# A live-key pick of two rounds and a whole-row round, expert folds read from PSUM, and a separate ring for scaled class rows

## The edit

Three things change. Two rounds instead of three are taken from the 16 parts (256 candidates), followed by one MAX8 over the whole row of 2,048, so that the sort runs over 264 columns; the smallest of the last eight tells whether live keys may be left over, and the slower branch first removes those eight from the row. The expert folds read one operand from PSUM: the biases are copied to a PSUM bank, the biased expert 0 is written to PSUM, and each operation is cut into thirds of 11 slots. GpSimd writes the rows scaled by the high part into a contiguous ring of six groups in the room that holds prepared weights earlier (so it first waits for the preparation and for the stores of zeros that read from there), and no longer in place.

```diff
@@ -41,7 +41,8 @@
 UPPER = 16
 FIXED = 6
 PARTS = 16
-TAKE = 24
+TAKE = 16
+PICKED = PARTS * TAKE + 8
 KEY0 = NODES // 2
 DEAD = -4.0e9
 LIVE = -1.0e8
@@ -209,7 +210,7 @@
         etmp = late[:, 3 * ECOL:4 * ECOL]
         gath = late[:, 0:CW * NF].rearrange("p (l f) -> p l f", f=NF)
         scans = gath
-        key = sb("key", [P, ECOL + PARTS * TAKE])
+        key = sb("key", [P, ECOL + 3 * P])
         tabs = sb("tabs", [P, 2 * ECOL])
         cls_tab = tabs[:, 0:ECOL]
         lkey_tab = tabs[:, ECOL:]
@@ -257,6 +258,7 @@
         prep_free = EXPERTS * SLOTS * H - RBLK * STEP_W // 2
         rank_steps = [spread_room[:, prep_free:EXPERTS * SLOTS * H], key[:, 0:RBLK * STEP_W // 2]]
         rank_steps = [a.bitcast(F16).rearrange("p (j x) -> p j x", x=STEP_W) for a in rank_steps]
+        hi_rows = spread_room[:, 0:LO_RING * RBLK * P // 2].bitcast(F16).rearrange("p (q j c) -> p q j c", q=LO_RING, j=RBLK)
         lo_rows = late[:, 0:6 * RBLK * P // 2].bitcast(F16).rearrange("p (q j c) -> p q j c", q=LO_RING, j=RBLK)
         rloc, khi, klo = (key[:, 1600 + i * RCOLS:1600 + (i + 1) * RCOLS] for i in range(3))
         base_keep, start64 = key[:, ECOL + P:ECOL + 2 * P], key[:, ECOL + 2 * P:ECOL + 3 * P]
@@ -458,6 +460,7 @@
         REST = NODES - FULL * SLOTS
         PART_OF = [slice(UPPER, SLOTS), slice(0, UPPER), slice(0, SLOTS)]
         HALVES = [slice(0, 16), slice(16, SLOTS)]
+        THIRDS = [slice(k, k + SLOTS // 3) for k in range(0, SLOTS, SLOTS // 3)]
         EIGHTS = [slice(k, min(k + 8, SLOTS)) for k in range(0, SLOTS, 8)]
         MAGIC = 12582912.0
         PREP_STEPS = 14
@@ -804,7 +807,7 @@
 
             pe.wait_ge(scaled_ok, g + 1)
             pe.wait_ge(pos_ok, g + 1)
-            route_group(pe, lambda j: first_row(g * RBLK + j), lo_rows[:, g % LO_RING], rank_steps[g % 2])
+            route_group(pe, lambda j: hi_rows[:, g % LO_RING, j, :], lo_rows[:, g % LO_RING], rank_steps[g % 2])
 
         def route_more_pe(pe):
 
@@ -935,23 +938,28 @@
             pool.tensor_scalar(lo, lo, 0.5, 0.0, ALU.mult, ALU.add)
             pool.drain()
 
-        def scale_rows(pool, hi_row, lo_rows_, c):
+        def scale_rows(pool, row, lo_rows_, hi_row, c):
 
             for j in range(RBLK):
-                pool.tensor_scalar(lo_rows_[:, j, :], hi_row(j), klo[:, c + j:c + j + 1], 0.0, ALU.mult, ALU.add)
+                pool.tensor_scalar(lo_rows_[:, j, :], row(j), klo[:, c + j:c + j + 1], 0.0, ALU.mult, ALU.add)
             pool.drain()
             for j in range(RBLK):
-                pool.tensor_scalar(hi_row(j), hi_row(j), khi[:, c + j:c + j + 1], 0.0, ALU.mult, ALU.add)
+                pool.tensor_scalar(hi_row(j), row(j), khi[:, c + j:c + j + 1], 0.0, ALU.mult, ALU.add)
             pool.drain().then_inc(scaled_ok, 1)
 
         def first_rows_pool(pool, g):
 
             if g == 0:
                 pool.wait_ge(cnt_ev, 1)
+                pool.wait_ge(prep_ev, PREP_STEPS)
+                pool.wait_ge(nt_st, 16)
+                pool.wait_ge(hsum_st, 16)
+                pool.wait_ge(pads_st, 16 * (EXPERTS + 1))
                 key_parts(pool, lkey_tab[:, 0:RCOLS], RCOLS)
             if g >= LO_RING:
                 pool.wait_ge(v_used, g - LO_RING + 1)
-            scale_rows(pool, lambda j: first_row(g * RBLK + j), lo_rows[:, g % LO_RING], g * RBLK)
+            scale_rows(pool, lambda j: first_row(g * RBLK + j), lo_rows[:, g % LO_RING],
+                       lambda j: hi_rows[:, g % LO_RING, j, :], g * RBLK)
 
         def route_more_pool(pool):
 
@@ -961,7 +969,7 @@
                     await_then_pass(pool, more_ok, i - (R_BIG - 1), pool_passed)
                     key_parts(pool, rloc[:, BIG:2 * BIG], BIG)
                     for q in range(BIG // RBLK):
-                        scale_rows(pool, lambda j: oh[:, q, j, :], lo_rows[:, q], q * RBLK)
+                        scale_rows(pool, lambda j: oh[:, q, j, :], lo_rows[:, q], lambda j: oh[:, q, j, :], q * RBLK)
 
         def chunk_pool(pool, t, first=False):
 
@@ -1092,7 +1100,9 @@
 
         def bounds_dve(v):
 
-            v.tensor_reduce(ecnt[:, 6:7], key[:, ECOL + TAKE - 1:ECOL + PARTS * TAKE:TAKE], axis=X, op=ALU.max)
+            v.max(key[:, ECOL + PARTS * TAKE:ECOL + PICKED], key[:, 0:ECOL])
+            v.drain()
+            v.tensor_copy(ecnt[:, 6:7], key[:, ECOL + PICKED - 1:ECOL + PICKED])
             v.drain().then_inc(ctl_mm, 1)
             score_weights(v)
             v.wait_ge(far_ok, 1)
@@ -1121,10 +1131,12 @@
         def extract_dve(v, nbig):
             more = nc.vector.value_load(ctl[0:1, 3:4], min_val=0, max_val=1)
             with v.If(more == 1):
-                order_dve(v, nbig, key[:, :])
+                v.match_replace(key[:, 0:ECOL], key[:, ECOL + PARTS * TAKE:ECOL + PICKED], key[:, 0:ECOL], 4 * DEAD)
+                v.drain()
+                order_dve(v, nbig, key[:, 0:ECOL + PICKED])
             with v.Else():
 
-                keys = key[:, ECOL:]
+                keys = key[:, ECOL:ECOL + PICKED]
                 for b in range(FIXED):
                     with v.If(nbig > b):
                         for q in range(BIG // 8):
@@ -1336,13 +1348,21 @@
         def fold_experts(v):
 
 
-            for e in range(EXPERTS):
-                v.tensor_tensor(ye[:, e], ye[:, e], mid(b2r[:, e, :], SLOTS), ALU.add)
-            v.drain()
+            bias = bank6[:, 256:512].rearrange("p (e h) -> p e h", e=EXPERTS)
+            first = wide[:, 0:SLOTS * H].rearrange("p (s h) -> p s h", h=H)
+            v.tensor_copy(bias, b2r[:, :, :])
+            v.drain()
+            for a in THIRDS:
+                v.tensor_tensor(first[:, a], ye[:, 0, a], mid(bias[:, 0, :], SLOTS // 3), ALU.add)
             for e in range(1, EXPERTS):
-                v.tensor_tensor(ye[:, e], ye[:, e], ye[:, 0], ALU.subtract)
-            v.drain()
-            v.tensor_tensor(ye[:, 0], ye[:, 0], h0[:, :, :], ALU.add)
+                for a in THIRDS:
+                    v.tensor_tensor(ye[:, e, a], ye[:, e, a], mid(bias[:, e, :], SLOTS // 3), ALU.add)
+            v.drain()
+            for e in range(1, EXPERTS):
+                for a in THIRDS:
+                    v.tensor_tensor(ye[:, e, a], ye[:, e, a], first[:, a], ALU.subtract)
+            for a in THIRDS:
+                v.tensor_tensor(ye[:, 0, a], first[:, a], h0[:, a, :], ALU.add)
             v.drain()
 
         def combine(v, i):
```

## The program it belongs to

```python
'edge_index': jax.random.randint(ks[6], (2, N_EDGES), 0, B * N, jnp.int32)   # N_EDGES = 262144, B * N = 16384
...
def _forward(x, edge_index, W_gat, att_src, att_dst, b_gat, ln_gamma, ln_beta, W1, b1, W2, b2):
    h = (x_flat @ W_gat).reshape(M, HEADS, NUM_EXPERTS)          # M = 4160
    src = jnp.concatenate([edge_index[0], loops])
    dst = jnp.concatenate([edge_index[1], loops])
    a_src = (h * att_src).sum(-1)
    a_dst = (h * att_dst).sum(-1)
    e = jax.nn.leaky_relu(a_src[src] + a_dst[dst], negative_slope=0.2)
    e_max = jax.ops.segment_max(e, dst, num_segments=M)
    ee = jnp.exp(e - e_max[dst])
    denom = jax.ops.segment_sum(ee, dst, num_segments=M)
    alpha = ee / (denom[dst] + 1e-16)
    msg = h[src] * alpha[:, :, None]
    agg = jax.ops.segment_sum(msg, dst, num_segments=M).reshape(M, HEADS * NUM_EXPERTS) + b_gat
    scores = _layernorm(agg, ln_gamma, ln_beta).reshape(M, HEADS, NUM_EXPERTS).mean(1)
    topk_s, topk_i = jax.lax.top_k(scores, TOP_K)                # TOP_K = 2
    w = jax.nn.softmax(topk_s, axis=-1)
    for ei in range(NUM_EXPERTS):
        g = jnp.where(topk_i == ei, w, 0.0).sum(-1)
        hh = jax.nn.gelu(x @ W1[ei] + b1[ei], approximate=False)
        out = out + g[..., None] * (hh @ W2[ei] + b2[ei])
```

## The kernel as it stood

| What | Value |
|---|---|
| the profiled execution, its time and its span | 574.89 us, 573.0 us |
| busy: VectorE, GpSimd, TensorE, ScalarE | 477.4, 371.0, 320.1, 245.6 us |
| chain that ended last: GpSimd's gathers (L921) | 29% of the span |
| the same chain: GpSimd's scaling (L944, L941) | 12% and 11% |
| scaling to the high rows (L944), 160 instructions | 82.3 us, mean 674 ns |
| scaling to the low rows (L941), 160 instructions | 70.2 us, mean 464 ns |
| GpSimd's longest wait: for the end of the class counts on TensorE (L771) | 67.0 us |
| TensorE's longest wait for GpSimd's scaled rows (L945 to L797) | 7.3 us, until 267.74 us |
| VectorE's last normalized rows before the node table (L906) | five instructions from 270.24 us, 2.63 us in all |
| first gather issued | at 285.89 us |
| VectorE's wait for the last gathers (L1596) | 16.9 us, until 507.67 us |

### Its profile

One profiled execution on the slowest core, in us unless ns is written; L12 is line 12 of the kernel. 1 busy time (PEld: TensorE's weight loads), 2 busy tenths in 40 slices (PEclk: granted clock), 3 DMA queues, 4 the chain that ended last, 5 costly groups with the idle time before them and its releaser, 6 DMA issues.

```text
span 573.0 us, 7940 instructions
## 1 busy us (share of the span) xinstructions
PE 320.1 (56%) x2164; PEld 258.9 (45%) x2164; DVE 477.4 (83%) x1579; ACT 245.6 (43%) x604; POOL 371.0 (65%) x549
## 2 busy tenths in 40 slices
PE   0596778785475665084899998897879100000000
PEld 0591668785465665074656565665757100000000
DVE  3997879869999999999779999999995699244886
ACT  0122220418685868555322228977892200000432
POOL 4060000499999999996077777777767778777710
PEclk9999657889596969577655555756786555555555
DMA  9600000030000000003153222222121583112011
GB/s 259 132 16 1 2 1 1 2 148 1 1 1 2 1 1 1 1 1 77 48 124 53 41 40 40 31 34 35 21 39 28 150 192 115 9 10 64 11 42 37
DMA packets 39242, 25.93 MB, mean 45 GB/s; under 512 B 33226, under 2 KB 37275, under 8 KB 37911
## 3 DMA queue, kind: packets, MB, share of 16 engines
q1 hardware_dynamic: 31143, 22.69, 14.8%
q0 software_dynamic: 6304, 2.43, 5.2%
q10 hardware_dynamic: 1744, 0.25, 0.3%
HBM read 13.99 MB, written 11.35 MB: 44 GB/s over the span
## 4 chain that ended last, share of the span: by engine, by line
POOL 58%; issue 24%; POOLq 6%; SPq 5%; DVE 3%; PE 2%; DMA 1%; DVEq 1%; ACT 0%
POOL late L921 29%; POOL spread_room L944 12%; POOL late L941 11%; POOL key L1004 5%; POOLq L945 2%; SPq L1728 2%; SPq L1736 2%; POOLq L1069 1%; POOLq L942 1%; PE wide L2006 1%; DVE spread_room L1358 1%; DMA b2r<-in_b 1%; SPq L1730 1%; DMA key<-scan_tab,endi 0%; PE bank L797 0%
## 5 line engine op out<-in xcount | busy, mean ns | idle before, releaser
L921 POOL DMA_INDIRECT late<-node_tab,srci x164 | 166.8, 1017 | 70.9 <-issue 70.9
L944 POOL TENSOR_SCALAR spread_room<-spread_room,key 128x128 f16<-128x128 f16 x160 | 82.3, 674 | 1.6 <-issue 1.6
L651 PEld LDWEIGHTS wide<-w,oh 128*128 128x128 f32 x264 | 52.7, 296 | 46.2 <-issue 33.8
L941 POOL TENSOR_SCALAR late<-spread_room,key 128x128 f16<-128x128 f16 x160 | 70.2, 464 | 2.3 <-issue 2.3
L557 ACT ACTIVATE spread_room<-wlin,iota 128x160 bf16<-128x160 bf16 x198 | 64.6, 421 | 0.4 <-DVEq L1481 0.4
L651 PE MATMUL wide<-w,oh 128*128 128x64 f32 x264 | 59.0, 395 | 5.2 <-ACT oh L690 5.2
L642 PE MATMUL wide<-uT,w 64*128 64x512 f32 (+1 forms) x72 | 58.6, 938 | 0.0
L723 PE MATMUL wide<-eye,u 128*128 128x128 f32 x112 | 22.7, 382 | 56.6 <-DVE u L906 56.2
L723 PEld LDWEIGHTS wide<-eye,u 128*128 128x128 f32 x112 | 19.5, 201 | 58.8 <-DVE u L906 57.6
L927 POOL TENSOR_SCALAR key<-tabs 128x160 f32<-128x160 f32 x1 | 0.3, 325 | 67.0 <-PE bank L771 67.0
L1236 DVE SCALAR_TENSOR_TENSOR oh<-iota,late,bank 128x128 f16<-128x128 f32 x160 | 43.7, 339 | 0.0
(11 more groups left out here) (358 smaller groups left out, 886.5 us busy)
## 6 DMA issues: line engine op xcount, KB each, us to landing
spread_room<-ye_tab SPq DMA_DIRECT2D x4, 1056.0 KB, 10.9
ye_tab<-oh SPq DMA_DIRECT2D x64, 64.0 KB
late<-node_tab,srci POOLq DMA_INDIRECT x164, 4.0
spread_room<-in_x SPq DMA_DIRECT2D x4, 576.0 KB, 10.5
late<-in_edge_index SPq DMA_DIRECT2D x2, 1024.0 KB, 6.4
tab_save<-tabs SPq DMA_DIRECT2D x1, 2048.0 KB, 6.3
scan_tab<-late SPq DMA_DIRECT2D x1, 1536.0 KB, 5.9
h<-h_tab SPq DMA_DIRECT2D x1, 1056.0 KB, 8.0
```

The source lines that it names most:

```text
L651: last = pe.matmul(wide[:, (2 + b) * 512 + H * r4:(2 + b) * 512 + H * r4 + H], hidT[:, b, P * r4:P * r4 + P], w2[:, e, :], start=True, sto ...
L921: pool.indirect_dma_start(gath[:, l, :], None, node_tab, bass.IndirectOffsetOnAxis(ap=srci[:, l:l + 1], axis=0)).then_inc(signal, 16)
L941: pool.tensor_scalar(lo_rows_[:, j, :], hi_row(j), klo[:, c + j:c + j + 1], 0.0, ALU.mult, ALU.add)
L944: pool.tensor_scalar(hi_row(j), hi_row(j), khi[:, c + j:c + j + 1], 0.0, ALU.mult, ALU.add)
```

## Timing with the edit

Change in run time: -2.8%.

The changed kernel takes 560.8 us (median; 559.04 to 562.15) against 576.85 us before: a ratio of 0.9719, 95% interval 0.9675 to 0.9763, so 16.1 us or 2.8% faster. The two profiled executions stand at 562.15 us (span 560.2 us) and 574.89 us (span 573.0 us), which is 12.8 us apart in span, less than the medians are; what follows splits these 12.8 us.

A forecast was written before the change was run, and what follows sets the result against it. VectorE was taken to bound the kernel up to the node table, then GpSimd's issue of gathers through to the lower slots' merge. 577.1 - 10.5 (first gather) - 9.5 (fold) = 557.1 us, range 553.5 to 562.0.

The forecast's parts named there:

- The keys: Choice and sort of live keys: one MAX8 replacing the third round saves 5.15 us, 120 fewer sorted columns 5.0 us.
- the way to a slower kernel: Key sort: a row keeps eight or more live keys, the 2,312-column branch runs, near 640 us; chance of slower 0.02.
- From there to the first gather: Up to the node table: VectorE sets the end, its 10.15 us pass nearly whole, first gather 10.5 us sooner.
- GpSimd's scaling: Before the node table: contiguous high rows shorten scaling some 8 us or more, worth only 0.5 us or so.
- The fold: Expert fold: VectorE additions of two SBUF tensors hold up eight gathers; PSUM operands should give back 9.5 us.
- The rival, that shorter instructions alone do it: Fold in thirds, operands in SBUF: gathers take about 0.95 us, time falls some 9 us; no chance given.

## Looking back

### Why the prediction was right, and 4 us too far

**The sum.** The forecast was 557.1 us, in a range of 553.5 to 562.0; measured were 560.8 us. 20 us of gain were forecast and 16.1 came. The main cause of the gain is two separate stretches of work taken off the path. With the new choice and sort of the keys alone the kernel took 568.04 us, 9.0 us less than before; with the new fold alone 566.12 us, 10.9 us less; with the new ring for scaled rows alone 578.63 us, no measurable difference. Alone, the two gains come to 19.9 us, as much as was forecast for them; together they brought less. With keys and fold changed but not the ring the kernel took 562.57 us, 12.8 us less than the kernel before beside it (575.38), and with all three changes 16.1 us less. In ratios the two gains alone come to 3.7% and the two together without the ring to 2.3%, which is further apart than their intervals; the whole change stands between, at 2.8%. So it is in their combination that the forecast was too high.

**The keys, as forecast at the source.** The step read: one round over the parts becomes one MAX8 over the row (5.15 us), and 120 fewer columns save 0.125 us in each of 40 instructions (5.0 us). In the two traces: MAX8 over 2,048 columns 2.29 us, over 264 columns 0.43 us instead of 0.56; the class rows started 9.9 us sooner. Eight or more left-over live keys in some row, the way to a slower kernel, did not occur: the short sort ran.

**From there to the first gather, the term that was mis-sized.** The forecast was that the first gather would come 10.5 us sooner. In the two profiled executions, 12.8 us apart in all, it came 6.1 us sooner: 285.89 to 279.75 us. The gain was still 10.5 us where the first layer's rows are added up (136.46 to 125.92 us), 7.9 us at the last norm (270.24 to 262.39) and 6.1 at the gather. The step that failed took VectorE to be the only bound from the keys to the node table. TensorE's transposes and products stand between VectorE's pieces in every layer and behind the last norm. In both kernels TensorE idles 9 to 22 us before the bursts of the second layer and later ones, and its granted clock is 0.5 (1.2 GHz) when they begin; behind the last norm it began at 1.0 (2.4 GHz) in the kernel before and at 0.5, after 3.2 us of idling, in the changed one. How soon it comes back differs from run to run. In the stretch from 115 to 124 us the kernel before, the one with the fold alone and the one with the fold only cut in thirds run the same instructions; the clock was 0.81, 1.00 and 0.58, and VectorE waited 2.4, 0.8 and 3.1 us for TensorE. When TensorE was kept busy with products of zeros where it idles in the changed kernel, its granted clock rose from between 0.72 and 0.85 to between 0.88 and 0.98, the way from the last norm to the first gather took 15.2 us instead of 17.4 (the kernel before took 15.7), the layers 0.9 us less, and the kernel took 557.02 us; another 2.5 us by which its first gather came sooner were there before the first of these products ran. So the clock behind the last norm is shown in the traces as a price of about 2 us.

What remains is 2.7 us lost in the layers, from the first layer's rows to the last norm (133.8 us before, 136.5 after). Of these, 1.7 us are pauses of VectorE over 0.15 us (4.9 us in sum instead of 3.2), nearly all of the difference in two waits for TensorE in the third layer of the changed kernel:

```profile
181.22 0.19 DVE L2082 COPY yrow<-bank 128x32 f32<-128x32 f32 x1 [0.77 <-PE bank L736]
...
182.67 1.22 DVE L2088 TENSOR_TENSOR xc<-wide,yrow 128x1024 f32<-128x1024 f32 x1 [0.80 <-PE wide L743]
```

TensorE's clock over the first 14.8 us of that layer's work was 0.69, against 0.87 before; kept busy, neither wait was there. VectorE itself was busy 127.5 us instead of 126.5, spread over many instructions. Why is open: all three kernels with the ring, the one kept busy among them, took 135.5 to 136.5 us for this stretch, and the five without it 133.5 to 134.3, but one execution of each was traced. In the medians the missing 4 us can't be divided, since the intervals of these kernels overlap (ratios 0.9681 and 0.9719).

The Trainium skill, in "TensorE: Matmul & The Clock Gate", section "Part 1: The HAM clock gate", says that the throttle depends on the engine's recent activity and that the point at which it lifts varies from run to run. The traces agree: 0.81, 1.00 and 0.58 over the same stretch of the same instructions.

**GpSimd's scaling.** The step read: some 8 us shorter or more, worth only 0.5 us. The contiguous rows took 462 instead of 674 ns each, 12.6 us less in all, and alone brought nothing. But the forecast did not see that sooner keys make GpSimd the last to finish: with the keys changed and the rows still scaled in place, VectorE waited 6.3 us for the last routing. The ring takes that wait away (from the last norm to the first gather 17.4 us instead of 24.7), but in the traces most of it was lost again ahead of the last norm, which came 5.2 us later with the ring; whether the ring is the cause is not shown. Without the ring the change took 562.57 us, 2 to 3 us above the whole change, within the scatter.

**The fold, right in size and mechanism.** The step read: a VectorE addition of two SBUF tensors holds GpSimd up, one operand in PSUM frees it, 9.5 us. Inside the old fold eight gathers took 19.6 us; inside the new one a gather starts every 1.25 us, and with the new fold alone the kernel took 566.12 us, 10.9 us less. The rival, that shorter instructions alone do it, was tried: with thirds but everything in SBUF the kernel took 572.65 us, 4.4 us less. A gather then started every 1.60 us, two VectorE instructions, against every 2.27 us, one long instruction, before. The gathers ended 0.82 us behind the end of a VectorE instruction in both. So a gather waits for the instruction under way; cutting gives half of the loss back, and reading from PSUM the rest.

The Trainium skill, in "SBUF — State Buffer", section "Who interferes with whom", says that a VectorE instruction with two SBUF inputs contends with GpSimd instructions that read SBUF, and infers that it does not hold up the making of DMA descriptors. The first half agrees with GpSimd's scaling here (2 instructions in 2.3 us against 8 in 2.5). The second does not carry over to these gathers: GpSimd's indirect DMAs took 1.96 us instead of 0.95 beside such instructions, and the measurement decides. They also read their row numbers from SBUF, and no run here parts that reading from the making of the descriptors.

**A loss that nobody forecast.** In the changed kernel's trace one gather took 3.86 us, beside 33 VectorE instructions of one bf16 input in SBUF that lasted 4.01 us:

```profile
358.92 3.86 POOL L924 DMA_INDIRECT late<-node_tab,srci  x1 [0.30 <-issue]
```

```profile
358.65 4.01 DVE L1553 TENSOR_SCALAR tabs<-tabs 128x192 bf16<-128x192 bf16 x33
```

In the trace before, the same 33 took 4.29 us and the gathers beside them 0.94 us each. Of the 7.2 us between the 20 us of the forecast and the 12.8 us of the profiled pair, 4.4 us lie at the first gather and 2.9 us here. Of the eight traces it fell in full in the three that have both the new keys and the new fold, in part in the two with the fold alone changed or cut (2.15 and 3.34 us), and not at all in the three with the old fold, though the fold itself runs over 100 us later. A gather that started 0.25 us behind the first of the 33 took 0.94 us with the keys alone changed; one that started 0.27 us behind took 3.86 us here. So the phase of the two may decide it, or something else that goes with the new fold: it is not shown. Reading these instructions' input from PSUM was not tried.

### What to carry to other kernels

Where GpSimd issues gathers on the critical path, look at what VectorE runs beside it: an instruction with two SBUF tensors holds each gather until it ends, so put one operand in PSUM, and cut the instruction short if that can't be done. Price a VectorE saving at the point where the next engine takes over, not at its source: if TensorE idles before the short bursts of a chain, its low clock can take part of the gain, and a different part in each run (VectorE's wait behind one such burst was 0.8, 2.4 and 3.1 us in three traces here). And when one engine is moved ahead, check the engine that had been level with it.

### What was not expected of the hardware

- Gathers beside long VectorE additions of two SBUF tensors run in step with them: one per 2.27 us beside instructions of 2.29 us, one per two instructions of 0.81 us.
- A run of 33 short bf16 instructions either held one gather for 3.86 us, or let three or more pass at 0.94 to 0.97 us and took 4.2 to 4.3 us instead of 4.0. What decides it is open.
- The gathers' median time from issue to landing rose from 4.0 us to 6.4 us in the changed kernel (5.4 with the fold alone, 4.2 with the keys alone, 7.1 without the ring). The cause was not looked for; it leaves VectorE 5.0 us of waiting behind the fold where GpSimd was done at 492.5 us.
